# A graph network on one core: the loop order of the count evictions in its first pass

### Which function is being tuned?

```python
def _gin_conv(x, src, dst, W_a, b_a, W_b, b_b):
    agg = jax.ops.segment_sum(x[src], dst, num_segments=N)
    h = agg + x
    h = jax.nn.relu(h @ W_a + b_a)
    return h @ W_b + b_b
...
h = jax.nn.relu(_gin_conv(x, src, dst, W1, b1, W2, b2))      # pass "gin1"
out = _gin_conv(h, src, dst, W3, b3, W4, b4)                 # pass "gin2"
```

### What does the change do?

Only the order in which one instruction walks over its data changes. Before, an eviction read bank 0 of its two from end to end and then bank 1 (block q outermost), and its writes were runs of 5 bytes, one for each tile m, 200 bytes apart. After, tile m is outermost and q is inside it: 5 floats are read from the first bank, 5 from the second, then the next 5 of the first, and the writes of a tile are 10 bytes that lie together. The place of every element in SBUF and in PSUM, the counts and all waits are as before.

```diff
@@ -1325,7 +1325,7 @@
                 def turn_(turn):
 
                     for x in range(2):
-                        out_ = staged_counts[:, x, 0:NT * PN].rearrange("p (m q w) -> p q m w", q=PAIR, w=KN)
+                        out_ = staged_counts[:, x, 0:NT * PN].rearrange("p (m q w) -> p m q w", q=PAIR, w=KN)
...
-                            nc.scalar.activation(out_[:, KSTEP * e:KSTEP * (e + 1), :, :],
-                                                 ps[:, 2 * ring:2 * ring + KSTEP, 0:KC].rearrange("p q (m w) -> p q m w", w=KN),
+                            nc.scalar.activation(out_[:, :, KSTEP * e:KSTEP * (e + 1), :],
+                                                 ps[:, 2 * ring:2 * ring + KSTEP, 0:KC].rearrange("p q (m w) -> p m q w", w=KN),
                                                  ACT.Copy, saturate=False).then_inc(evicted.sem, 1)
```

### What did one profiled run look like?

One profiled execution on the slowest core, in us unless ns is written; L12 is line 12 of the kernel. 1 busy time (PEld: TensorE's weight loads), 2 busy tenths in 40 slices (PEclk: granted clock), 3 DMA queues, 4 the chain that ended last, 5 costly groups with the idle time before them and its releaser, 6 DMA issues.

```text
span 12186.8 us, 159456 instructions
## 1 busy us (share of the span) xinstructions
PE 7911.0 (65%) x44902; PEld 5663.5 (46%) x44902; DVE 6720.8 (55%) x18838; ACT 2011.5 (17%) x1636; POOL 8107.8 (67%) x8452
## 2 busy tenths in 40 slices
PE   5999899899876666667666666666666600312325
PEld 3555366576654455545554554545455400311324
DVE  8888211212366666666666666666666611543557
ACT  5999200000011111101111111111111100000000
POOL 5332377476577777767777776777777657777771
PEclk7999799999978888877888777787888755756667
DMA  2333355598700000011000000100000021222221
GB/s 83 124 122 119 102 161 160 155 290 255 225 13 13 13 13 13 13 15 15 13 13 13 13 13 11 18 13 13 13 13 13 12 38 33 61 46 46 62 48 39
DMA packets 655610, 746.87 MB, mean 61 GB/s; under 512 B 265849, under 2 KB 395675, under 8 KB 655109
## 3 DMA queue, kind: packets, MB, share of 16 engines
q10 hardware_dynamic: 199808, 395.94, 10.0%
q0 software_dynamic: 267776, 156.25, 8.7%
q1 hardware_dynamic: 187654, 190.17, 5.1%
HBM read 566.06 MB, written 175.70 MB: 61 GB/s over the span
## 4 chain that ended last, share of the span: by engine, by line
POOL 52%; issue 17%; PE 17%; DVE 3%; DMA 1%; ACT 0%; SPq 0%; POOLq 0%; DVEq 0%; ACTq 0%
POOL work L832 52%; PE ps L999 13%; PE ps L933 1%; PE ps L1068 1%; PE ps L1151 1%; PE ps L1162 0%; PE ps L1179 0%; DVE nodes L1643 0%; PE ps L1185 0%; PE ps L1177 0%; SPq L637 0%; DVE work L1563 0%; PE ps L1113 0%; PE ps L1031 0%; DVE nodes L2077 0%
## 5 line engine op out<-in xcount | busy, mean ns | idle before, releaser
L832 POOL DMA_INDIRECT work<-tab_sp,nodes x4992 | 4724.4, 946 | 1725.9 <-issue 1521.2
L1046 PE MATMUL ps<-work 128*128 128x192 f32 x9984 | 2665.3, 411 | 1908.8 <-DVE work L1711 1860.7
L1046 PEld LDWEIGHTS ps<-work 128*128 128x128 f32 x9984 | 1987.8, 231 | 2485.2 <-issue 1457.9
L1938 DVE TENSOR_TENSOR work<-work,ps 128x192 f32 x4992 | 1747.0, 350 | 716.6 <-PE ps L1046 372.2
L832 POOL DMA_INDIRECT work<-tab_att,nodes x1664 | 1605.1, 965 | 626.6 <-issue 626.6
L1031 PE MATMUL ps<-work,wk 128*32 128x144 f32 x10080 | 1759.5, 327 | 2.3 <-DVE work L1938 2.3
L1363 ACT ACTIVATE work<-zero 128x2496 f32<-128x2496 f32 x318 | 725.4, 2282 | 5448.5 <-PE ps L1031 5443.1
L1711 DVE TENSOR_TENSOR work<-work,ps 128x512 f32<-128x512 f32 x1248 | 855.7, 686 | 1334.3 <-DMA work<-tab_sp,nodes 1310.3
L1031 PEld LDWEIGHTS ps<-work,wk 128*32 128x32 f32 x10080 | 1147.3, 124 | 556.0 <-issue 362.8
L1926 DVE TENSOR_TENSOR work<-work,ps 128x384 f32<-128x384 f32 x2496 | 1365.1, 547 | 0.0
L999 PE MATMUL ps<-nodes,work 128*96 128x400 fp8e4 (+1 forms) x6958 | 1249.6, 335 | 62.8 <-DVEq L1889 62.8
(11 more groups left out here) (276 smaller groups left out, 6274.1 us busy)
## 6 DMA issues: line engine op xcount, KB each, us to landing
nodes<-counts_d ACTq DMA_DIRECT2D x639, 550.0 KB
counts_d<-nodes SPq DMA_DIRECT2D x50, 2475.0 KB, 8.4
work<-tab_sp,nodes POOLq DMA_INDIRECT x4992, 2.4
work<-edge_rows SPq DMA_DIRECT2D x112, 320.0 KB
edge_rows<-work ACTq DMA_DIRECT2D x104, 320.0 KB, 2.2
work<-tab_att,nodes POOLq DMA_INDIRECT x1664
work<-tab_gcn,nodes POOLq DMA_INDIRECT x704
work<-tab_h,idx POOLq DMA_INDIRECT x576
```

The costliest lines, as they stand in the source:

```text
L832: pool.indirect_dma_start(out=rows(p, r)[:, t, 0:ROW[p]], out_offset=None, in_=TABLE[p], in_offset=bass.IndirectOffsetOnAxis(ap=place, axi ...
L1046: last = nc.tensor.matmul(moment_place(t), u0[:, s % 2, t % SUB, :], vb[:, t % AHEAD, :, :].rearrange("p k j -> p (k j)"), start=True, sto ...
L1938: v.tensor_tensor(to, to, got, ALU.add).then_inc(mom_added.sem, 1)
```

### How fast was the old version?

| what | us |
|---|---|
| time, median of 3 runs (lowest and highest) | 12190.66 (12188.31 to 12194.11) |
| time of the profiled execution | 12188.56 |
| span of the profiled execution | 12186.8 |
| first eviction (L1336) starts | 159.5 |
| last eviction starts | 1256.7 |
| ACT busy, whole span | 2011.5 |
| of it L1336 | 1099.4 |

### What was predicted before the run?

ACT's evictions (L1336) were taken to set the pace at 1.098 us each; 0.874 without hops + 0.112 write runs + 0.02 read hops = 1.006, say 1.01, so 90 us less over 1000: 12100 us, range 12050 to 12345.

### Faster or slower?

Faster: a run takes 1.4% less time than it did.

| | before | after |
|---|---|---|
| time, median (lowest to highest), us | 12189.67 (12188.31 to 12194.11), 4 runs | 12020.35 (12018.31 to 12021.54), 4 runs |
| time of the profiled execution | 12188.56 | 12018.31 |
| last eviction starts | 1256.7 | 1088.0 |
| ACT busy in L1336 | 1099.4 | 929.9 |

The changed kernel takes 0.9861 of the time before, 95% interval 0.9849 to 0.9872: 169 us less. The forecast was 12100 us with a range from 12050 to 12345.

A forecast was written before the change was run, and what follows sets the result against it.

### What carries over to other kernels?

When ACT writes one-byte elements in short runs, look at where the runs begin before counting them: on multiples of 8 bytes, runs of 5 and of 10 bytes cost almost what one long run does. In the dearest steps here, runs of 10 bytes cost 1.2 ns more each, and runs of 5 bytes (1194 - 879) / 196 = 1.6 ns. Other element sizes were not measured. Between two loop orders of one eviction like this, take the one whose writes are aligned or long and let the PSUM side do the hopping. When a floor decides how far a gain can go, don't read it from the busy share of an engine that waits; make the bound engine faster in a test kernel and see where the pace stops.

### What was not expected of the hardware?

- ACT's read of PSUM costs the same whether it changes bank once, 196 times or 980 times in 980 floats: 0.879 us each.
- ACT's writes of one-byte floats, 196 runs of 5 bytes: 0.893 us with every start on a multiple of 8, 1.096 to 1.123 us without.
- Runs of 10 bytes whose starts are 0, 2, 4 and 6 behind a multiple of 8: 878, 920, 920 and 996 ns an eviction.
- ACT's pace changed by 0.002 us at most when PE's busy time fell from 109.6 to 90.9 of 120 us and DVE's from 102.7 to 79.3: no contention to see.
